# Wide sums on quarter tiles, a last chunk in two parts, and own far weights added by TensorE

### What does this kernel compute?

```python
def rec(inputs, W0, W1):                 # inputs: (b, 32 fields, 32)
    x = inputs
    res = []
    for W in (W0, W1):
        prev = x.shape[1]
        z = jnp.einsum('bhd,bmd->bhmd', inputs, x).reshape(b, n * prev, k)
        x = jnp.einsum('bpd,pj->bjd', z, W)
        res.append(x)
    return jnp.sum(jnp.concatenate(res, axis=1), axis=-1)
...
e = jnp.stack([tbl_f[ids[:, f]] for f in range(32)], axis=1)
h = jnp.concatenate([rec(e, W0, W1), dense_ctx], axis=1)
h = jnp.maximum(h @ W_top1 + b_top1, 0.0)
h = jnp.maximum(h @ W_top2 + b_top2, 0.0)
y = h @ W_top3
```

### Which lines change?

- The wide step's matmuls, each over 128 contraction rows and 128 columns, become matmuls over 64 rows and 64 columns on quarters of the array, of the near step's shape. Wide and far sums now share PSUM banks 2 and 3.
- `form_chunk` does wide, far, near in this order. It waits for all saves of the chunk before at its start, and for the far products and the near products apart; VectorE forms the far products first.
- The last chunk is gathered, turned, multiplied and formed in two parts of four groups.
- VectorE no longer adds the own far weights to the moved ones. `turn_far` multiplies the moved weights by the identity and adds two more products with the identity, of the own weights, in the same PSUM columns, where a transpose stood.
- ScalarE saves the fields of chunks 0 and 1. VectorE saves fields ahead of far. Squares are saved in a function of their own, and the terms are summed in the order squares, fields, far, near.
- `LATE` goes from 7 to 6; the tower's first step comes ahead of the sums; the last context product comes ahead of the last `add_parts`.

```diff
+        WIDE_COL = BANK // 2
         near_bank = [psum[:, n, :].rearrange("p (g q h) -> p h g q", q=TWO, h=F) for n in range(2)]
-        far_bank = psum[:, 2, :].rearrange("p (x h) -> p h x", h=HALF)
-        wide_bank = psum[:, 3, :].rearrange("p (x r f) -> p r f x", r=F // F4, f=F4)
+        far_bank = psum[:, 2:4, 0:WIDE_COL].rearrange("p b (x h) -> p h b x", h=HALF)
+        wide_bank = psum[:, 2:4, WIDE_COL:BANK].rearrange("p r (n q k f) -> p k f n r q", q=TWO, k=F // F4, f=F4)
+
+        def side_of(sums, side):
+
+            return sums.rearrange("p f (n s r q) -> p s f n r q", s=QPC, r=2, q=TWO)[:, side]
...
-        LATE = 7
+        LATE = 6
+
+
+        FIELDS_BY_ACT = 2
+
+        def parts_of(c):
+
+            if c < NC - 1:
+                return [(c, 0, GC)]
+            return [(c, 0, QUAD), (c + 1, QUAD, GC)]
...
-                                            ).then_inc(gathered[c % CT], 16)
+                                            ).then_inc(gathered_last if c == NC - 1 and j >= QUAD
+                                                       else gathered[c % CT], 16)
...
-            def add_own_far(half):
-
-                dve.wait_ge(moved_far_ready, half + 1)
-                i, h = half * HALF, (1 - half) * HALF
-                for n in range(2):
-                    cols = moved_far[:, n * F4:(n + 1) * F4, half * SQ:(half + 1) * SQ]
-                    last = nc.vector.tensor_tensor(
-                        cols, cols, left_view(h + n * F4, i, i + F4, (((1, 0, 0), F4), ((0, 0, 1), SQ))), ALU.add)
-                last.then_inc(own_far_added, 1)
...
-            def turn_rows(c):
-
-                dve.wait_ge(gathered[c % CT], (c // CT + 1) * GC * 16)
-                if c >= SLOTS:
+            def turn_rows(c, first, end):
+
+                if end < GC:
+                    dve.wait_ge(gathered[c % CT], (c // CT * GC + end) * 16)
+                elif first:
+                    dve.wait_ge(gathered_last, (end - first) * 16)
+                else:
+                    dve.wait_ge(gathered[c % CT], (c // CT + 1) * GC * 16)
+                if c >= SLOTS and not first:
                     dve.wait_ge(products_ready, c - SLOTS + 1)
                     dve.wait_ge(blocks_ready, c - SLOTS + 1)
                     dve.wait_ge(near_formed, c - SLOTS + 1)
-                nc.vector.transpose(stems[:, c % SLOTS, :, 0:F], rows[:, c % CT, :]).then_inc(stems_ready, 1)
-                nc.vector.transpose(turned[c % SLOTS], rows[:, c % CT, :]).then_inc(rows_turned, 1)
-
-            def form_products(c):
-
-                dve.wait_ge(rows_turned, c + 1)
-                dve.wait_ge(stems_ready, c + 1)
...
+                own = rows[:, c % CT, first * D:end * D]
+                nc.vector.transpose(stems[:, c % SLOTS, first:end, 0:F], own).then_inc(stems_ready, 1)
+                nc.vector.transpose(turned[c % SLOTS][:, first * F:end * F], own).then_inc(rows_turned, 1)
+
+            def form_products(c, n, first, end):
+
+                dve.wait_ge(rows_turned, n + 1)
+                dve.wait_ge(stems_ready, n + 1)
+                own = pairs[:, c % SLOTS, first:end, :]
...
                 for half in range(2):
...
+                last.then_inc(far_products_ready, 1)
+                for s in range(1, F4):
+                    m, start = F4 - s, near_row(s, 0, 0)
+                    last = nc.vector.tensor_tensor(own[:, :, start:start + 4 * m].rearrange("p g (u i) -> p g u i", u=4),
+                                                   by_quarter[:, :, :, 0:m], fields[:, :, :, s:F4], ALU.mult)
                 last.then_inc(products_ready, 1)
+
+            def prepare(c):
+                for n, first, end in parts_of(c):
+                    turn_rows(c, first, end)
+                    form_products(c, n, first, end)
 
             def save_far(c):
 
                 if c // 2 >= KEPT:
                     dve.wait_ge(parts_summed, c // 2 - KEPT + 1)
                 dve.wait_ge(far_formed, c + 1)
-                nc.vector.tensor_copy(chunk_of(far_t, c), far_bank).then_inc(far_saved, 1)
-                dve.wait_ge(wide_formed, c + 1)
...
+                if c >= FIELDS_BY_ACT:
+                    for side in range(QPC):
+                        fields = side_of(chunk_of(field_t, c), side)
+                        for k in range(F // F4):
+                            last = nc.vector.tensor_copy(fields[k * F:(k + 1) * F],
+                                                         wide_bank[side * SIDE:side * SIDE + F, k])
+                    last.then_inc(fields_saved, 1)
+
+                dve.wait_ge(squares_saved, c + 1)
+                if c < FIELDS_BY_ACT:
+                    dve.wait_ge(fields_saved, c + 1)
+                nc.vector.tensor_copy(chunk_of(far_t, c).rearrange("p h (b x) -> p h b x", b=2), far_bank
+                                      ).then_inc(far_saved, 1)
+
...
             form_moved_far(1)
-            add_own_far(0)
-            add_own_far(1)
             form_moved_near(3).then_inc(moved_near_ready, 1)
...
             def form_blocks(c):
 
                 slot = c % SLOTS
...
+                for n, first, end in parts_of(c):
+                    act.wait_ge(stems_ready, n + 1)
+                    if c >= SLOTS and not first:
+                        act.wait_ge(near_formed, c - SLOTS + 1)
+                    groups = slice(first, end)
+                    fields = stems[:, slot, groups, 0:F]
...
-            def save_near(c):
+            def save_squares(c):
                 if c // 2 >= KEPT:
                     act.wait_ge(parts_summed, c // 2 - KEPT + 1)
-                act.wait_ge(wide_formed, c + 1)
+                act.wait_ge(far_formed, c + 1)
...
                 last.then_inc(squares_saved, 1)
+
+            def save_near(c):
                 act.wait_ge(near_formed, c + 1)
...
+            def save_fields(c):
+                act.wait_ge(far_formed, c + 1)
...
+                last.then_inc(fields_saved, 1)
...
+            save_squares(0)
             save_near(0)
+            save_fields(0)
             for k in range(NF):
                 save_v(FAR_AT + k, v_far[:, k * HPB:(k + 1) * HPB, :])
             for _ in form_blocks(2):
                 pass
+            save_squares(1)
             save_near(1)
             for k in range(SQUARED // HPB):
                 save_v(SQUARE_AT + k, v_square[:, k * HPB:(k + 1) * HPB, :])
+            save_fields(1)
             act.wait_ge(tower_loaded, 16 * 6)
             for c in range(CT - 1, NC):
                 _, sums, tower = TURNS[c]
                 if c >= LATE:
+                    save_squares(c - 1)
+                    if tower and tower[1] == 0:
+                        save_x(tower[0])
                     save_near(c - 1)
-                    if tower[1] == 0:
-                        save_x(tower[0])
                 for _ in form_blocks(c):
                     pass
                 if c < LATE:
+                    save_squares(c - 1)
                     save_near(c - 1)
-                if tower and tower[1]:
+                if tower:
                     tower_step(tower[1], tower[0])
                 for n, step in sums:
                     if step:
                         save_parts(n)
-                if tower and not tower[1]:
-                    tower_step(0, tower[0])
+            save_squares(NC - 1)
             save_near(NC - 1)
...
             def form_chunk(c):
...
+                for part, first, end in parts_of(c):
+                    pe.wait_ge(blocks_ready, part + 1)
+                    if c and not first:
+                        pe.wait_ge(fields_saved, c)
+                        pe.wait_ge(squares_saved, c)
+                        pe.wait_ge(far_saved, c)
+                    for g in range(first, end):
+                        n, side = divmod(g, QPC)
                         for r, own in enumerate(halves):
-                            last = mm(psum[columns, r, g * SIDE:(g + 1) * SIDE], pairs[own, slot, g, columns],
-                                      blocks[own, slot, g, r * TWO:(r + 1) * TWO, :].rearrange("p q h -> p (q h)"),
-                                      start=True, stop=True, tile_position=(own.start, columns.start))
-                last.then_inc(near_formed, 1)
+                            mm(psum[halves[side], 2 + r, WIDE_COL + n * SIDE:WIDE_COL + (n + 1) * SIDE],
+                               stems[own, slot, g, :],
+                               blocks[own, slot, g, r * TWO:(r + 1) * TWO, :].rearrange("p q h -> p (q h)"),
+                               start=True, stop=True, tile_position=(own.start, halves[side].start))
+                    pe.wait_ge(far_products_ready, part + 1)
+                    for g in range(first, end):
+                        bank, n = divmod(g, QUAD)
+                        for half, columns in enumerate(halves):
```

(130 more changed lines are left out.)

### What does the profiler show before the change?

One profiled execution on the slowest core, in us unless ns is written; L12 is line 12 of the kernel. 1 busy time (PEld: TensorE's weight loads), 2 busy tenths in 40 slices (PEclk: granted clock), 3 DMA queues, 4 the chain that ended last, 5 costly groups with the idle time before them and its releaser, 6 DMA issues.

```text
span 193.3 us, 7990 instructions
## 1 busy us (share of the span) xinstructions
PE 179.6 (93%) x3438; PEld 153.7 (80%) x3438; DVE 134.8 (70%) x445; ACT 117.1 (61%) x321; POOL 127.8 (66%) x150
## 2 busy tenths in 40 slices
PE   1799999964799999999999999999999999999895
PEld 1455555353688999999999899999999999998794
DVE  6620799999999999996839673929691929596200
ACT  2236787975380978794739562919580947585521
POOL 2877788788777777777777777777777777710000
PEclk9999999999669999999999999999999999999978
DMA  4999200000000000000000100100011100000000
GB/s 134 271 239 247 57 10 12 17 7 15 11 16 15 17 17 17 17 16 14 17 17 15 22 14 17 15 16 14 17 17 17 19 15 15 17 12 3 3 3 0
DMA packets 12487, 6.95 MB, mean 36 GB/s; under 512 B 3346, under 2 KB 12178, under 8 KB 12452
## 3 DMA queue, kind: packets, MB, share of 16 engines
q1 hardware_dynamic: 8356, 4.33, 9.8%
q0 software_dynamic: 4096, 2.11, 6.4%
HBM read 6.43 MB, written 0.00 MB: 33 GB/s over the span
## 4 chain that ended last, share of the span: by engine, by line
PE 69%; DVE 17%; DMA 4%; POOL 4%; ACT 3%; issue 3%; DVEq 0%
PE psum L639 67%; DVE moved_near L388 6%; DMA rows<-in_rows,idx 4%; POOL rows L304 4%; PE psum L685 2%; DVE moved_far L364 2%; DVE pairs L442 2%; DVE moved_far L376 1%; DVE pairs L447 1%; ACT w_sb L532 1%; DVE w_sb L462 1%; ACT blocks L518 1%; DVE stems L430 1%; ACT near_first L539 1%; DVE moved_square L411 1%
## 5 line engine op out<-in xcount | busy, mean ns | idle before, releaser
L304 POOL DMA_INDIRECT rows<-in_rows,idx x128 | 126.6, 989 | 41.4 <-issue 38.7
L639 PE MATMUL psum<-blocks,pairs 64*64 64x64 f32 (+1 forms) x1536 | 37.5, 226 | 3.1 <-DVE w_space L458 2.7
L639 PEld LDWEIGHTS psum<-blocks,pairs 64*64 64x64 f32 (+1 forms) x1536 | 34.0, 139 | 8.0 <-issue 7.0
L518 ACT COPY blocks<-stems 32x256 f32<-32x256 f32 x64 | 25.5, 399 | 0.6
L639 PE MATMUL psum<-w_rest,w_sb 128*128 128x400 f32 x64 | 23.6, 533 | 1.0 <-DVE w_rest L331 1.0
L442 DVE TENSOR_TENSOR pairs<-psum,stems 128x224 f32<-128x224 f32 (+6 forms) x112 | 23.9, 283 | 0.5
L532 ACT COPY left_space<-psum 32x128 f32<-32x128 f32 x64 | 16.5, 258 | 10.1 <-PE psum L639 9.4
L639 PEld LDWEIGHTS psum<-w_rest,w_sb 128*128 128x128 f32 x64 | 12.9, 204 | 11.5 <-issue 2.5
L532 ACT COPY w_sb<-psum 32x128 f32<-32x128 f32 x64 | 16.5, 258 | 7.8 <-PE psum L639 7.1
L447 DVE TENSOR_TENSOR pairs<-psum,stems 128x512 f32<-128x512 f32 x32 | 20.5, 681 | 0.0
L639 PE MATMUL psum<-left_space,top 128*128 128x128 f32 (+1 forms) x144 | 20.2, 296 | 0.2 <-ACT left_space L631 0.2
(11 more groups left out here) (81 smaller groups left out, 226.0 us busy)
## 6 DMA issues: line engine op xcount, KB each, us to landing
w_sb<-in_L_rec_W SPq DMA_DIRECT2D x4, 512.0 KB, 7.1
rows<-in_rows,idx POOLq DMA_INDIRECT x128, 2.4
top<-in_W_top SPq DMA_DIRECT2D x2, 512.0 KB
w_space<-in_L_rec_W SPq DMA_DIRECT2D x2, 256.0 KB, 3.4
w_sb<-in_L_rec_W SPq DMA_DIRECT2D x4, 128.0 KB, 6.4
ids_sb<-in_ids SPq DMA_DIRECT2D x1, 64.0 KB, 1.8
dense<-in_dense_ctx SPq DMA_DIRECT2D x1, 32.0 KB, 4.1
top_ctx<-in_W_top SPq DMA_DIRECT2D x1, 32.0 KB
```

The costliest lines, as they stand in the source:

```text
L304: pool.indirect_dma_start(rows[:, c % CT, j * D:(j + 1) * D], None, table, bass.IndirectOffsetOnAxis(idx[:, g:g + 1], 0)).then_inc(gathere ...
L518: last = nc.scalar.copy(blocks[own, slot, :, q, :], fields[own, :, :])
L639: return nc.tensor.matmul(*args, **kw)
```

### What were the times without the change?

| | before |
|---|---|
| median of 3 runs | 195.29 us (193.78 to 195.32) |
| profiled execution: its time, its span | 195.11 us, 193.3 us |
| mean granted TensorE clock | 0.973 |
| busy: TensorE matmul, VectorE, ScalarE, GpSimd | 179.6, 134.8, 117.1, 127.8 us |
| chain that ended last, by engine | PE 69%, DVE 17%, DMA 4%, POOL 4%, ACT 3%, issue 3% |
| VectorE's own far sums (line 376) | 4 operations, 2.5 us |

### Did it help?

New time over old: 1.0441, so slower.

The changed kernel takes 203.18 us (median of 4 runs, 202.64 to 203.43) against 194.53 us for the kernel before beside it: a ratio of 1.0441, interval 1.0378 to 1.0503. It is slower by 4.4%. The profiled execution has a span of 201.3 us against 193.3, at a mean granted clock of 0.983 against 0.973, so a lower mean clock isn't the cause.

A forecast was written before the change was run, and what follows sets the result against it. GpSimd's row gathers were taken to bound the late kernel, so only the halved last chunk counted: sum near 180.5 us instead of 183.03, 2.5 less, tower unchanged in length. Predicted 192.6 us, range 190.2 to 194.8.

The forecast's parts named there:

- the far sums: Far sums leave VectorE, 2.5 us; most of what is removed earlier was said not to reach the end.
- The copies that ScalarE takes over: In chunks 0 and 1, copies leave VectorE for ScalarE; counted among removed work that mostly cannot reach the end.
- The gathers as the limit: Late in the kernel, nothing makes GpSimd's gathers faster; TensorE reaches them some chunks sooner and waits there.
- the halved last chunk: Last chunk: TensorE starts its second half at about 173.2 us instead of 175.52; the sum ends 2.5 us earlier.
- One term inside it: Last chunk, from the start of the squares' save to the last partial sum: about 6.4 us instead of 5.36.
- The wide step: In each chunk, about 0.5 us of wide matmuls removed; most of it not reaching the end.
- The rival named: TensorE's new waits for rows lower its clock, stretching tail sums and tower: near 198 us; slower by over 1%, chance 0.11.

### Why was the prediction wrong?

The forecast was 192.6 us, faster by about 1%; the kernel takes 203.18 us, slower by 4.4%.

**The main cause.** The work between chunks 0 and 2 grew, on the path that sets the end. TensorE's turning of the far weights went from 2.0 to 12.6 us, and behind it VectorE, after a wait of 13.2 us in all, could go on only when ScalarE had saved chunk 1's fields. Chunk 2 started 8.5 us late, and so did chunk 15; the last chunk then took 1.2 us longer and the tail behind it 1.7 us less, and the kernel ended 8.0 us late. Added alone to the kernel before, the new far step made it 2.1% slower (198.4 us), with chunks 2 and 15 both 4.3 us late. With the saves alone put back on VectorE, the changed kernel took 199.35 us; with the far weights alone put back, 199.66; with both, 197.12, still 1.6% over the kernel before. By the starts of chunk 15, the far step costs 3.1 to 5.2 us of the 8.5 and the late saves 1.5 to 3.6, by which of the two is undone first; 1.7 is left with both undone. These are single executions, whose chunk 0 alone starts up to 1.1 us apart. By the ratios to the kernel before, the far step is worth 0.9 to 1.3 points of the 4.4 and the saves 1.5 to 1.9; as the intervals are about 0.7 points to either side, their order isn't settled.

Not all of the 10.6 us that TensorE got reached chunk 1, which started 6.0 us late: 4.7 us filled waits of 1.96 and 2.73 us for VectorE that TensorE had had on either side of the turns.

**The step that failed.** The forecast counted the far sums only as 2.5 us that leave VectorE, and said that TensorE would reach the gathers some chunks sooner. It gave the products that replace them no price. There are 96 matmul instructions where 16 transposes stood. With the same instructions grouped by shape the step takes 8.45 us instead of 12.6. The spacing in the two orders gives 0.115 us for a 128-wide instruction, 0.053 for a 64-wide one and 0.17 for each change of shape: 32 x 0.115 + 64 x 0.053 + 32 x 0.173 = 12.6 us. So 5.5 us are changes of shape and 7.1 are products. This sum returns the 12.6 us because its terms were read from it; what checks it is a kernel in which all 96 instructions are 128 wide, at 0.112 us each. The Trainium skill, TensorEngine Tiling (Array Packing), section Tiling Modes, says that "Changing tiling mode (not just tile) drains the TensorE"; the trace shows 0.17 us lost at each change, not the drain itself.

**The copies that ScalarE takes over**, the saves of the fields of chunks 0 and 1, were counted as relief for VectorE. But ScalarE did the second of them behind its other work, from 61.42 to 63.55 us, and VectorE's next save, and all its additions behind that, waited for it. With these copies put back on VectorE, that next save began at 59.23 us instead of 63.68.

**The gathers as the limit.** The forecast held the end to the last gather and took its gain, 2.5 us, from the halved last chunk, whose second half TensorE was to start on as its rows came in. In the changed kernel the last gather was issued at 166.15 us and the last rows were turned at 183.27. TensorE reached the chunk only at 184.03, when no rows were left to wait for; from 97.8 us on it had been busy for 85.8 of 86.2 us. The chunk in two parts, with the new order of its sums, lost time instead: from its start to the last partial sum took 8.7 us instead of 7.5, 0.5 more up to the start of the squares' save and 0.7 more behind it. One term inside it was near: 6.06 us from the start of the squares' save to that sum, where 6.4 was said.

**The wide step.** The forecast took off 0.5 us a chunk for its smaller matmuls. The step itself falls from 0.98 to 0.63 us, and the far and near steps take about 0.1 longer, so chunk 3's three steps take 2.83 us instead of 3.07: 0.24 a chunk. Waits that come with the new order use much of it up: with the far weights and the field saves both put back on VectorE, chunk 3 waits 1.20 us for saves and chunk 6 0.89 us for its blocks. These were read from the trace, and not undone one by one, so the cause of the 1.6% left stays open.

**The rival named** was a lower granted clock, from TensorE's waits for rows. It isn't what happened: there were no such waits late in the kernel, the mean was 0.983 against 0.973, and in the tail TensorE's last 32 tower products took 3.84 us against 5.47 before. The clock did fall around the late save, to 0.75 on average from 57.33 to 69.48 us; but in the kernel before it was 0.73 from 48.5 to 61.

### What carries over to other kernels?

Work that is moved to the engine that sets the pace has to be priced there, instruction by instruction, before the relief on the other engine is counted: here 2.5 us of VectorE became 10.6 us of TensorE. Matmuls of different tile shapes are best issued in groups of one shape, where the sums allow it: the grouped order here formed other far weights than the reference, so it shows the price and not a finished kernel. And a copy given to a less busy engine must also come early enough in that engine's own order, or its readers wait for everything ahead of it.

### What was not expected of the hardware?

- A change between 128x128 and 128x64 matmuls costs 0.17 us (32 changes against 8: 12.59 against 8.45 us for the same 96 instructions).
- Adding to PSUM columns that the product just ahead has written costs nothing measurable: 0.112 us an instruction of 128x128, against 0.115 with separate columns for each product.
- A float32 turn by a transpose is one instruction of about 0.12 us (16 in 1.99 us); by a product with the identity it is two of 0.115 (32 instructions for 16 fields).
